# A graph network in four layers on one core: two of the last layer's eight basis products are made in the propagation before it and stored in rows of 384, and the messages' copies on ScalarE are set between its scalings

### What is the reference?

```python
x = _layernorm(x + _L0_gnn_ref(...))     # sums over edges, a two-layer network
x = _layernorm(x + _L1_gnn_ref(...))     # two graph convolutions
x = _layernorm(x + _L2_gnn_ref(x, edge_index))
x = _layernorm(x + _L3_gnn_ref(x, edge_index, edge_type_16, ...))

def _L2_gnn_ref(x, edge_index):          # the propagation ("appnp")
    # norm = dinv[src] * dinv[dst], with self loops
    agg = segment_sum(x[src] * norm[:, None], dst, num_segments=n)
    h = (1.0 - 0.1) * agg + 0.1 * x
    return x + relu(h)

def _L3_gnn_ref(vfts, adjs, rels, ..., weight, comp, ..., update):   # weight: 8 x 128 x 128, comp: 16 x 8
    w_rel = (comp @ weight.reshape(B, D_NODE * D_OUT)).reshape(R, D_NODE, D_OUT)
    srcs_dense = einsum('nd,rdo->rno', vfts, w_rel)
    srcs = alphas[rels] * srcs_dense[rels, src]      # alphas: one for each edge type as used here
    vrps = zeros.at[dst].add(srcs)
    vrps = vrps.at[dst].add((vfts @ update)[dst])
    return relu(vrps)
```

### Which lines change?

`x3_t` gets rows of 384: x3 and its products with bases 0 and 1. The propagation turns each normalised group on TensorE (TURN), ScalarE copies it, TensorE multiplies it by two bases (PROD), ScalarE and VectorE each copy half of the products into `yo` (TAKE), and the store of the wide rows follows; here there are eight `yo` buffers and eight `u` buffers. In both calls of `propagate` the block STORE of ScalarE's step stands at the end of the step; it stood at its start. The second convolution keeps two `yo` buffers and its lags of 8 (NORM) and 9 (STORE). The messages gather rows of 384 into eight slots, make six bases on TensorE, take bases 0 and 1 from the gathered rows, and VectorE's first two operations of a tile add ScalarE's first two parts as they go; GpSimd's addition is left out. The basis weights are loaded once, in the setup, instead of at the messages' start. In the messages ScalarE's three copies stand after the scalings of tiles 1 and 2 and of tile 3.

```diff
+    MOVED = 2
+    XW = (MOVED + 1) * D
...
-    y1_t, yz_t, y2_t, x3_t, msg_t = (table(n) for n in ("y1_t", "yz_t", "y2_t", "x3_t", "msg_t"))
+    y1_t, yz_t, y2_t, msg_t = (table(n) for n in ("y1_t", "yz_t", "y2_t", "msg_t"))
+    x3_t = table("x3_t", XW)
...
+                for h in range(2):
+                    weight(relw[:, h * B // 2:(h + 1) * B // 2, :],
+                           rel_w[h * B // 2:(h + 1) * B // 2].rearrange("b d o -> d b o"))
...
-        def idx_gather(pool, q, u, m, idx, tabs, idx_in, slot_sem, turn):
+        def idx_gather(pool, q, u, m, idx, tabs, idx_in, slot_sem, turn, width=D):
...
-                    out=tabs[0][:, m * G + t, 0:D], out_offset=None, in_=tabs[1][:, :],
+                    out=tabs[0][:, m * G + t, 0:width], out_offset=None, in_=tabs[1][:, :],
...
+          Y = 2 if bias_form else 8
+          U = 4 if bias_form else 8
...
-            yo = [sb(f"yo{i}", [P, G, D]) for i in range(2)]
+            u = [sb(f"u{i}", [P, G, D]) for i in range(U)]
+            yo = [sb(f"yo{i}", [P, G, D if bias_form else XW]) for i in range(Y)]
+            xT = [] if bias_form else [sb(f"xT{i}", [P, G * P]) for i in range(2)]
...
-            LOAD, SEL, SUM, SCALE, MIX, STAT, ROOT, SHIFT, NORM, STORE = 1, 1, 2, 3, 4, 5, 6, 7, 8, 9
+            LOAD, SEL, SUM, SCALE, MIX, STAT, ROOT, SHIFT, NORM = 1, 1, 2, 3, 4, 5, 6, 7, 8
+            TURN, PROD, TAKE, STORE = (NORM, NORM, NORM, 9) if bias_form else (9, 9, 10, 11)
+            DEEP = HEAD if bias_form else HEAD + UNROLL
...
+                    if not bias_form and on(TURN):
+                        q, b = s - TURN, (m - TURN) % Y
+                        pe.wait_ge(y_ready, G * (q + 1))
+                        if on(TURN + 1):
+                            pe.wait_ge(xT_ready, q)
+                        for t in range(G):
+                            ins = nc.tensor.transpose(xTp[:, t * P:(t + 1) * P], yo[b][:, t, 0:D], ident[:])
+                        ins.then_inc(turned, 1)
...
-                sweep(step, SUM)(pe)
+                    if not bias_form and on(PROD):
+                        q, b = s - PROD, (m - PROD) % 2
+                        pe.wait_ge(xT_ready, q + 1)
+                        if on(PROD + 2):
+                            pe.wait_ge(p_low, q - 1)
+                            pe.wait_ge(p_high, q - 1)
+                        for t in range(G):
+                            ins = nc.tensor.matmul(pp[b][:, t, :], xT[b][:, t * P:(t + 1) * P],
+                                                   relw[:, 0:MOVED, :].rearrange("p b d -> p (b d)"), start=True,
+                                                   stop=True)
+                        ins.then_inc(p_done, 1)
+                sweep(step, SUM if bias_form else PROD, DEEP)(pe)
...
                 def step(s, m, on):
-                    if on(STORE):
-                        q, b = s - STORE, (m - STORE) % 2
-                        act.wait_ge(y_ready, G * (q + 1))
-                        act.dma_start(grouped(to_t, q), yo[b][:]).then_inc(y_out[b], 16)
                     if on(NORM):
-                        q, b, c = s - NORM, (m - NORM) % 2, (m - NORM) % 4
+                        q, b, c, d = s - NORM, (m - NORM) % Y, (m - NORM) % U, (m - NORM) % 2
                         act.wait_ge(nm_ready, 2 * (q + 1))
-                        if on(NORM + 2):
-                            act.wait_ge(y_out[b], nth(q - 2, b, 2))
-                        for t in range(G):
-                            nc.scalar.activation(yo[b][:, t, :], u[c][:, t, :], ACT.Identity, bias=nm[b][:, t:t + 1],
-                                                 scale=rd[b][:, t:t + 1]).then_inc(y_ready, 1)
+                        if on(NORM + Y):
+                            act.wait_ge(y_out[b], nth(q - Y, b, Y))
+                        for t in range(G):
+                            nc.scalar.activation(yo[b][:, t, 0:D], u[c][:, t, :], ACT.Identity, bias=nm[d][:, t:t + 1],
+                                                 scale=rd[d][:, t:t + 1]).then_inc(y_ready, 1)
+                    if not bias_form and on(TURN):
+                        q, b = s - TURN, (m - TURN) % 2
+                        act.wait_ge(turned, q + 1)
+                        if on(TURN + 2):
+                            act.wait_ge(p_done, q - 1)
+                        nc.scalar.copy(xT[b][:], xTp[:]).then_inc(xT_ready, 1)
...
+                    if not bias_form and on(TAKE):
+                        q, b, y = s - TAKE, (m - TAKE) % 2, (m - TAKE) % Y
+                        act.wait_ge(p_done, q + 1)
+                        nc.scalar.copy(yo[y][:, 0:G // 2, D:XW], pp[b][:, 0:G // 2, :]).then_inc(p_low, 1)
+                    if on(STORE):
+                        q, b = s - STORE, (m - STORE) % Y
+                        act.wait_ge(y_ready, G * (q + 1))
+                        if not bias_form:
+                            act.wait_ge(p_low, q + 1)
+                            act.wait_ge(p_high, q + 1)
+                        act.dma_start(grouped(to_t, q), yo[b][:]).then_inc(y_out[b], 16)
+                sweep(step, STORE, DEEP)(act)
+                for q in range(NG - Y, NG):
+                    act.wait_ge(y_out[q % Y], nth(q, q % Y, Y))
...
+                    if not bias_form and on(TAKE):
+                        q, b, y = s - TAKE, (m - TAKE) % 2, (m - TAKE) % Y
+                        dve.wait_ge(p_done, q + 1)
+                        nc.vector.tensor_copy(yo[y][:, G // 2:, D:XW], pp[b][:, G // 2:, :]).then_inc(p_high, 1)
...
-          SLOTS = 4
+          SLOTS = RING
...
-            xs = sb("xs", [P, SLOTS * G, D])
+
+            xs = sb("xs", [P, SLOTS * G, XW])
...
+            low, high = slice(MOVED, B // 2), slice(B // 2, B)
...
-            HOT, TURN, COEF, REL, REST, FINAL, STORE = 1, 2, 3, 4, 5, 6, 7
-            WEIGHTS = 11
+            HOT, TURN, COEF, REL, FINAL, STORE = 1, 2, 3, 4, 5, 6
+            WEIGHTS = 9
...
-                               (ab2c[:], row(ab2).to_broadcast([R, 1])),
-                               (relw[:, 0:B // 2, :], rel_w[0:B // 2].rearrange("b d o -> d b o")),
-                               (relw[:, B // 2:B, :], rel_w[B // 2:B].rearrange("b d o -> d b o"))):
+                               (ab2c[:], row(ab2).to_broadcast([R, 1]))):
...
+                            pool.wait_ge(acc, DV * G * (s - SLOTS + 1))
                             pool.sem_inc(turn, 1)
-                        idx_gather(pool, s, m, slot, sidx, (xs, x3_t), idx_in, src_in[slot], turn)
-                    if on(REST):
-                        q, w = s - REST, (m - REST) % 4
-                        pool.wait_ge(scaled, (B - DV) * G * (q + 1))
-                        half = parts[w][:, 0:2, :, :]
-                        nc.gpsimd.tensor_tensor(half, half, parts[w][:, 2:4, :, :], ALU.add).then_inc(rested, 1)
-                sweep(step, REST)(pool)
+                        idx_gather(pool, s, m, slot, sidx, (xs, x3_t), idx_in, src_in[slot], turn, XW)
+                sweep(step, 0)(pool)
...
-                                pe.wait_ge(acc, DV * (G * q + t - 1))
+                                pe.wait_ge(acc, DV * (G * q + t - 2) + DV - MOVED)
                                 pe.wait_ge(scaled, (B - DV) * (G * q + t - 1))
-                            for h in range(2):
+                            for part in (low, high):
                                 ins = nc.tensor.matmul(
-                                    rel[t % 2][:, h * B // 2:(h + 1) * B // 2, :].rearrange("p b d -> p (b d)"),
+                                    rel[t % 2][:, part, :].rearrange("p b d -> p (b d)"),
                                     xsT[:, c, t * P:(t + 1) * P],
-                                    relw[:, h * B // 2:(h + 1) * B // 2, :].rearrange("p b d -> p (b d)"),
-                                    start=True, stop=True)
+                                    relw[:, part, :].rearrange("p b d -> p (b d)"), start=True, stop=True)
...
-                    if on(TURN):
-                        q, b, c = s - TURN, (m - TURN) % 2, (m - TURN) % 4
-                        act.wait_ge(turned, q + 1)
-                        if on(TURN + 4):
-                            act.wait_ge(rel_done, G * (q - 3))
-                        nc.scalar.copy(xsT[:, c, :], xT_p[b][:]).then_inc(xT_ready, 1)
-                        act.wait_ge(turned_hot, q + 1)
-                        if on(TURN + 2):
-                            act.wait_ge(coef_done, q - 1)
-                        nc.scalar.copy(hotT[b][:], hot_p[0:G * R, 0:P]).then_inc(hotT_ready, 1)
-                    if on(COEF):
-                        q, c = s - COEF, (m - COEF) % 4
-                        act.wait_ge(coef_done, q + 1)
-                        if on(COEF + 4):
-                            act.wait_ge(acc, DV * G * (q - 3))
-                        nc.scalar.copy(coef[:, c, :, :], coef_p[:, 0:G * B].rearrange("p (t b) -> p t b", t=G)
```

(119 more changed lines are left out.)

1 line of the change is left out of this document (removed).

### What does the profiler show before the change?

One profiled execution on the slowest core, in us unless ns is written; L12 is line 12 of the kernel. 1 busy time (PEld: TensorE's weight loads), 2 busy tenths in 40 slices (PEclk: granted clock), 3 DMA queues, 4 the chain that ended last, 5 costly groups with the idle time before them and its releaser, 6 DMA issues. The chain is left out here.

```text
span 3705.7 us, 94035 instructions
## 1 busy us (share of the span) xinstructions
PE 3064.9 (83%) x18787; PEld 2423.0 (65%) x18788; DVE 2577.6 (70%) x9547; ACT 2437.7 (66%) x7362; POOL 2462.7 (66%) x2287
## 2 busy tenths in 40 slices
PE   0999999949999994767664766758999999978997
PEld 0888888838888884766664666654444444438997
DVE  4688888843434333777774777766888888868888
ACT  0577777746666663877774777765666666646777
POOL 3766666436666635777756777748888888845665
PEclk9999999979999997888887888878999999989999
DMA  2344444334444435777754555542222222236775
GB/s 56 91 122 117 122 117 115 104 85 139 131 134 133 132 95 140 203 205 197 210 162 113 158 149 154 152 124 63 67 65 66 66 65 68 64 86 181 220 225 165
DMA packets 758592, 468.80 MB, mean 127 GB/s; under 512 B 70627, under 2 KB 726798, under 8 KB 758382
## 3 DMA queue, kind: packets, MB, share of 16 engines
q1 hardware_dynamic: 436526, 208.70, 20.5%
q0 software_dynamic: 63296, 129.40, 12.8%
q10 hardware_dynamic: 258560, 128.39, 12.0%
HBM read 311.03 MB, written 154.25 MB: 126 GB/s over the span
## 5 line engine op out<-in xcount | busy, mean ns | idle before, releaser
L466 PE MATMUL gcn_sums<-gcn_ring,gcn_sel 128*128 x3344 | 521.9, 299 | 237.2 <-DMA gcn_ring<-yz_t,gcn_idx 65.0
L1447 PE MATMUL msg_rel<-msg_relw,msg_xsT 128*128 128x512 f32 x1568 | 704.8, 601 | 4.8 <-DVE msg_odd L1547 4.4
L466 PEld LDWEIGHTS gcn_sums<-gcn_ring,gcn_sel 128*128 128x128 f32 x3344 | 467.5, 209 | 256.9 <-issue 253.5
L1492 ACT ACTIVATE msg_parts<-msg_rel,msg_coef 128x128 f32<-128x128 f32 x1568 | 446.9, 368 | 275.4 <-PE msg_rel L1447 275.4
L1447 PEld LDWEIGHTS msg_rel<-msg_relw,msg_xsT 128*128 128x128 f32 x1568 | 288.3, 190 | 345.0 <-issue 235.4
L404 POOL DMA_INDIRECT gin_ring<-in_x,gin_idx x352 | 390.2, 1109 | 184.7 <-PE gin_sums L470 97.1
L504 DVE TENSOR_TENSOR gcn_sel<-dst_win,gcn_line 128x1024 f32<-128x1024 f32 (+1 forms) x222 | 254.1, 1155 | 330.7 <-PE gcn_sums L466 330.6
L466 PE MATMUL appnp_sums<-appnp_ring,appnp_sel 128*128 x1672 | 305.2, 315 | 189.0 <-DMA appnp_ring<-y_t,appnp_idx 67.5
L404 POOL DMA_INDIRECT gcn_ring<-y_t,gcn_idx x352 | 332.0, 943 | 184.3 <-PE gcn_sums L466 94.4
L404 POOL DMA_INDIRECT msg_xs<-x_t,msg_sidx x352 | 370.4, 1052 | 93.7 <-issue 84.6
L404 POOL DMA_INDIRECT gcn_ring<-yz_t,gcn_idx x352 | 350.3, 995 | 107.3 <-issue 101.8
(11 more groups left out here) (232 smaller groups left out, 7704.9 us busy)
## 6 DMA issues: line engine op xcount, KB each, us to landing
y_t<-gin_yo ACTq DMA_DIRECT2D x98, 256.0 KB, 2.6
gcn_yin<-y_t SPq DMA_DIRECT2D x98, 256.0 KB, 2.8
yz_t<-gcn_yo ACTq DMA_DIRECT2D x98, 256.0 KB, 2.4
gcn_yin<-yz_t SPq DMA_DIRECT2D x98, 256.0 KB, 5.5
gcn_rin<-y_t SPq DMA_DIRECT2D x98, 256.0 KB, 5.5
y_t<-gcn_yo ACTq DMA_DIRECT2D x98, 256.0 KB
appnp_yin<-y_t SPq DMA_DIRECT2D x98, 256.0 KB, 4.5
x_t<-appnp_yo ACTq DMA_DIRECT2D x98, 256.0 KB
```

Source lines behind the costliest of these rows:

```text
L466: ins = nc.tensor.matmul(sums[t], sel[:, i * G + t, :], rows[:, bass.ds(((where[t] + i) & last) * (D + 1), sums[t].shape[-1])], start=(i = ...
L1447: ins = nc.tensor.matmul(rel[t % 2][:, h * B // 2:(h + 1) * B // 2, :].rearrange("p b d -> p (b d)"), xsT[:, c, t * P:(t + 1) * P], relw[: ...
L1492: nc.scalar.activation(parts[c][:, i - DV, t, :], rel[t % 2][:, i, :], ACT.Copy, scale=coef[:, c, t, i:i + 1]).then_inc(scaled, 1)
```

### What were the times without the change?

| what | us |
|---|---|
| time, median of 3 (lowest, highest) | 3711.07 (3708.59, 3711.24) |
| the profiled execution: time, span | 3707.36, 3705.7 |
| first to last normalisation of the second convolution (L1201), 98 groups | 1454.6 to 1950.1 |
| the same of the propagation | 2003.2 to 2491.2 |
| first to last basis product (L1447) | 2518.6 to 3304.9 |
| busy over the span: PE, DVE, ACT, POOL | 3064.9, 2577.6, 2437.7, 2462.7 |

### What was expected?

It took ScalarE's store wait to bound the second convolution, TensorE's and ScalarE's added work to slow the propagation, and TensorE to pace the messages: 3711 + 165 + 85 + 12 - 55 - 28 = 3890 us, range 3790 to 3970.

### Did it help?

Run time went up by 2.5%.

The changed kernel takes 3798.86 us (median of 4 runs, 3797.56 to 3800.97), the kernel before 3709.83 us on the same chips (3699.97 to 3711.24): 1.0246 times as long, 95% interval 1.0228 to 1.0265. The profiled execution has a span of 3799.3 us, 93.6 us more than before.

The account below looks back on a forecast made before the run.

Parts of the forecast that it names:

- +165 us in the second convolution: Second convolution: normalisation waits about 3 us for the store just issued, added to ScalarE's 3.80: 6.8 us a group, +165 us.
- +85 in the propagation: Propagation: TensorE gets some 2.5 us of transposes and products beside its sums; 5.9 us a group for 5.03, +85 us.
- +12 for its deeper pipeline: Propagation: two more steps of pipeline depth cost about 12 us.
- -55 in the messages: Messages: eight halved products save 1.7 us, the coefficients' copy costs about 1.2 back; 7.4 us a group for 7.94, -55 us.
- -28 for the basis weights loaded earlier: Start of the messages: the 27.6 us wait for the basis weights' load goes, -28 us.
- The step: The prediction's working for the stage under discussion; over all stages it came to 3890 us.
- The way to the other side: Whole kernel: store lands in 2.3 us (+110), propagation +20, messages -130, weights -28: 3683 us; faster had chance 0.07.

### Why was the prediction right in direction and range, and where its terms missed?

The prediction said 3890 us, range 3790 to 3970, from five terms: +165 us in the second convolution, +85 in the propagation, +12 for its deeper pipeline, -55 in the messages and -28 for the basis weights loaded earlier. The kernel took 3798.86 us for 3709.83: slower, by 89 us where 180 were forecast, 9 us above the low edge of the range.

**Main cause.** The change is slower because it adds 46 us in the second convolution, 48 us in the propagation and 11 us between it and the messages, and gets only 11 us back in the messages; the two traces are 94 us apart. In the messages it loses again what it gains there: with six bases on TensorE instead of eight, and the rest of its changes there, the stage is 95 us of 786 shorter when the copies stay where they were, but ScalarE's copies now lie between and behind the scalings, the one of the coefficients behind tile 3's, and TensorE waits for that one in 95 groups, 81 us in all from 2640 to 3390 us. With only the three copies put back ahead of the scalings the kernel took 3711.82 us, 87 us less and level with the kernel before.

**Second convolution: right mechanism, three and a half times too large.** The step said that moving the store to the end of ScalarE's step, with two y buffers, makes the next normalisation wait for the store issued just before it, the full landing of about 3 us on top of 3.80 us of work. The wait exists: 157.7 us in the trace, none with four y buffers, where the kernel took 3751.75 us, 47 us less. But the stage grew by 46 us and not 165, 5.58 us a group and not 6.8. The step took the order of the program for the order of issue. In the trace a store is issued at 1809.71 us, ahead of nine activations (1809.77 to 1812.14) that precede it in the program. Over the stage's 82 waits the landing takes 3.7 us on average, more than the step's 3, but 1.8 us of it are covered by ScalarE's own work; that leaves 1.9 us to wait 82 times, 1.6 us a group, and 3.80 + 1.6 = 5.4 of the 5.58. The Trainium skill (Advanced Engine Details and Errata, Sequencer and Instruction Queues) has engine instructions wait in a queue of their own while the sequencer reads on; the trace agrees, with the issue 2.4 us ahead of its place. Before, ScalarE had 1.3 us of slack a group (5.11 - 3.80), and the wait used that up first.

**The landing itself.** From a store's issue to the normalisation that waited for it, the trace has 2.5, 2.9 and 6.0 us within 15 us of this stage, and 2.3 to 7.2 us over all of it, so one number for it, as in the step, does not carry far. The Trainium skill (DMA: Bandwidth & Descriptors, Anatomy of one DMA) states about 2.0 us of fixed cost, most of it the receipt of the write, for a DMA that GpSimd issues. These stores are issued by ScalarE, so no run here tests that figure; the shortest, 2.3 us, lies just above it, and 7.2 us far beyond.

**Propagation: the added work was right, the way it costs time was not.** The step put TensorE's added work at 2.5 us a group beside 3 to 3.5 us of sums, and so the group at 5.9 for 5.03. The added work measured 2.17 us (1.73 for the products, 0.44 for the transposes) and the sums 2.68: a group without waits takes 4.85 us, and by the step's own adding up nothing would have been lost. The mean is 5.52 us all the same, +48 us for +85. Before, most groups took 3.8 us and one in four 8 to 9, and GpSimd never waited more than 0.3 us for TensorE; now, until the last few, hardly any takes less than 4.8, and what a long group of 7 to 9 us loses, mostly one in eight, is not made up. In one of them TensorE stood for 1.88 us, then ran at the 1.2 GHz level (granted clock 0.50), and GpSimd's gather came 2.35 us late. What starts it stays open. Without transposes, products and their copies, the wide stores kept, the stage fell to 492 us and the kernel to 3759.96 us, 39 us less. So these together are the cause, and 768 KB a store instead of 256 is not. Which of them carries more, TensorE's work or ScalarE's and VectorE's copies, was not separated; TensorE is the fullest at 94%.

**Messages: the loss was seen, a second one missed.** The step halved half of the products (-1.7 us), charged 1.2 us because TensorE's coefficient product must wait for ScalarE's copy, and came to 7.4 us a group and -55 us. It is 7.89 us and -10.7 us. Between two groups TensorE stands 0.89 us longer than before, 0.85 us of it waiting for that copy. Another 0.78 us go inside the group, before tiles 2 and 3, where TensorE waits for buffers that ScalarE and VectorE have not yet emptied: they have idled 2.0 and 1.7 us while tile 0 came late, and then tile 0's scalings hold up tile 2. The step left out this second pass of the same delay: 0.89 + 0.78 us take back the 1.72 us gained. With TensorE's coefficient product moved behind tile 1, and ScalarE's order as changed, the wait for the copy is gone and the one inside the group shrinks: 6.57 us a group, 3665.17 us, 134 us less than the changed kernel.

**Weights: the step was wrong.** It took 27.6 us off, because TensorE's first work of the messages was released by the weights' load. Those 27.6 us were idle time that began in the stage before; the load was only the last of several events to end it. From the first gather of the edges' source rows to the first basis product it was 18.1 us before (2500.51 to 2518.6) and 18.7 us after (2607.47 to 2626.1): the first product comes behind three groups of gathers at 5 us each (after the change TensorE turns them at 2614.44, 2619.31 and 2624.31), and the weights' load was not what it waited for. The whole gap grew by 11.2 us, from 27.4 to 38.6 us: the last store is issued 7.5 us behind the last normalisation instead of 0.5, and the first read of x3 comes 10 us behind that store instead of 6. So the +12 us for two steps of depth was right in size, but depth is 7 us of it and the rest lies behind the last store; the -28 us was not there.

**The total.** The errors partly cancelled: 119 us too much in one stage, 37 in the next, against 44 us of gain in the messages and 28 for the weights that did not come. That the time lies within the range is in part luck. The way to the other side, 3683 us, has two slips: a store landing in 2.3 us gives +97 by the step's own working ((3.80 + 2.3 - 5.11) x 98) and not +110, and the 12 us for depth are left out; together they cancel.

### What carries over to other kernels?

Move a copy behind other work on its engine only after asking who waits for the buffer it empties: three copies set between and behind the scalings cost 85 us, TensorE waited for a 0.2 us one of them in every group, and moving the waiting product two tiles later on TensorE gave 134 us. An idle time put down to one releaser is not what removing that releaser saves; look at the next thing the same engine waits for, here the gathers. An engine whose work fits under the mean pace of a stage can still cost time where the stage runs in short and long groups: look at the shortest group too, here 3.8 us before and 4.8 after. When a store moves to a new place in the order, count its buffers again: two were enough with a step between store and reuse, and four gave back the 47 us when that step was gone.

### What did the runs show that I had not expected?

- A store's issue ran ahead of the engine's work that precedes it in the program. In one group of the second convolution it came directly behind the normalisation (1808.22, 1809.71), with nine activations of the program order still to come. That this needs their semaphores to be there already is my reading and was not tested.
- Wide rows cost the gathers little: 128 rows of 1.5 KB took GpSimd 1066 ns an instruction on average in the messages, for 1052 ns with rows of 512 bytes, and 1119 ns with TensorE's coefficient product moved, where a group took 6.57 us at 161 GB/s.
- The propagation kept its pace of 5.08 us a group at 253 GB/s and a DMA share of 0.81, when TensorE's added work and its copies were left out.
